# Seven block products for the receptance matmul, three input buffers, and a residual added by accumulating DMA

**Trace summary.** One profiled execution on the slowest core, in us unless ns is written; L12 is line 12 of the kernel. 1 busy time (PEld: TensorE's weight loads), 2 busy tenths in 40 slices (PEclk: granted clock), 3 DMA queues, 4 the chain that ended last, 5 costly groups with the idle time before them and its releaser, 6 DMA issues. The chain is left out here.

```text
span 3601.0 us, 84335 instructions
## 1 busy us (share of the span) xinstructions
PE 3476.2 (97%) x27796; PEld 2878.3 (80%) x27796; DVE 2640.7 (73%) x5834; ACT 2385.3 (66%) x4170; POOL 2061.1 (57%) x1830
## 2 busy tenths in 40 slices
PE   5999999999999999999999999978999999999999
PEld 4788888888888888888888888857777777777777
DVE  6787878787877777787878787757666666666664
ACT  3778788777787877778778777764444444444443
POOL 3676777777676767677777767662333333333333
PEclk9999999999999999999999999988999999999999
DMA  4544353444444444435354444331111111111111
GB/s 131 134 120 143 112 146 117 142 120 137 124 136 122 133 130 126 137 117 146 112 144 119 141 118 139 108 108 49 57 60 57 61 56 62 55 63 53 64 52 47
DMA packets 412454, 377.84 MB, mean 105 GB/s; under 512 B 31857, under 2 KB 326897, under 8 KB 412402
## 3 DMA queue, kind: packets, MB, share of 16 engines
q1 hardware_dynamic: 412402, 377.16, 35.0%
HBM read 242.30 MB, written 134.22 MB: 105 GB/s over the span
## 5 line engine op out<-in xcount | busy, mean ns | idle before, releaser
L398 POOL TENSOR_TENSOR probs_lo<-probs,probs_hi 128x512 f16<-128x512 f32 x1024 | 1182.5, 1163 | 587.7 <-ACT probs L457 587.5
L450 ACT ACTIVATE probs_hi<-bank,exp_scale 128x512 f16<-128x512 f32 x1024 | 702.8, 686 | 242.3 <-PE bank L863 229.2
L457 ACT ACTIVATE probs<-bank,exp_scale 128x512 f32<-128x512 f32 x1024 | 705.3, 689 | 85.7 <-POOL probs_lo L398 85.7
L763 DVE TENSOR_REDUCE row_max<-bank 128x2 f32<-128x512 f32 x1024 | 665.5, 682 | 9.0 <-PE bank L904 8.7
L1226 POOL TENSOR_TENSOR tanh_r<-tanh_r,y_sb 128x512 f32<-128x512 f32 x128 | 201.8, 1585 | 598.3 <-DVE tanh_r L1345 594.0
L904 PE MATMUL bank<-k_stack,q_stack 96*128 96x256 f16 x2048 | 397.6, 276 | 8.4 <-DVE row_max L763 6.0
L863 PE MATMUL bank<-q_stack,k_stack 97*128 97x256 f16 x2048 | 394.2, 273 | 2.4 <-DMA q_stack<-max_row 1.5
L885 PE MATMUL bank<-v_sb,probs_hi 128*128 128x65 f16 x2048 | 319.8, 196 | 44.8 <-POOL probs_lo L398 36.7
L1237 ACT ACTIVATE kact<-bank 128x512 f32<-128x512 f32 x128 | 76.6, 598 | 415.6 <-PE bank L1395 415.6
L885 PEld LDWEIGHTS bank<-v_sb,probs_hi 128*128 128x128 f16 x2048 | 196.9, 96 | 179.3 <-issue 77.4
L934 PE MATMUL bank<-ctx_hi,wk_hi 128*128 128x256 f32 x1024 | 311.6, 304 | 10.9 <-POOL ctx_lo L407 10.9
(11 more groups left out here) (166 smaller groups left out, 10711.9 us busy)
## 6 DMA issues: line engine op xcount, KB each, us to landing
k_stack<-parts_dram SPq DMA_DIRECT2D x384, 128.0 KB, 2.8
q_stack<-parts_dram SPq DMA_DIRECT2D x384, 128.0 KB, 2.8
ctx_raw<-in_ctx_t SPq DMA_DIRECT2D x64, 512.0 KB, 4.2
x_sb<-in_x SPq DMA_DIRECT2D x128, 256.0 KB, 3.1
parts_dram<-parts_k SPq DMA_DIRECT2D x128, 256.0 KB, 2.9
parts_dram<-parts_q SPq DMA_DIRECT2D x128, 256.0 KB, 2.5
res<-in_x SPq DMA_DIRECT2D x128, 256.0 KB, 2.8
x_dram<-res SPq DMA_DIRECT2D x128, 256.0 KB, 2.8
```

The lines of the kernel that those rows point to most:

```text
L398: nc.gpsimd.tensor_tensor(probs_lo[u % HALVES][:, :, :], probs[u % 2][:, :, :], probs_hi[u % HALVES][:, :, :], ALU.subtract).then_inc(prob ...
L450: nc.scalar.activation(probs_hi[u % HALVES][:, :, :].rearrange("p a t -> p (a t)"), st_bank[u % 2][:, :], ACT.Exp, scale=exp_scale[:, n % ...
L457: nc.scalar.activation(probs[u % 2][:, :, :].rearrange("p a t -> p (a t)"), st_bank[u % 2][:, :], ACT.Exp, scale=exp_scale[:, n % 2:n % 2 ...
L763: nc.vector.tensor_reduce(row_max[:, u, :], s_bank[u % 2][:, :].rearrange("p (j t) -> p j t", j=T), AX.X, ALU.max).then_inc(max_ready, 1)
```

**Starting point.**

| | before |
|---|---|
| median of 3 runs | 3606.27 us |
| the profiled execution's time / its span | 3602.97 us / 3601.0 us |
| PE, PEld busy, share of the span | 97%, 80% |
| DVE, ACT, POOL busy, share of the span | 73%, 66%, 57% |
| mean granted TensorE clock | 0.991 of full |

**Reference program.**

```python
x = x + tanh(g_xattn) * xattn(layernorm(x), ctx, ctx, ...)   # 64 x 256 x 512, 16 heads of 32
xn = layernorm(x)
x_prev = shift xn by one token (zero ahead of the first)
xr = mu_r * xn + (1 - mu_r) * x_prev
xk = mu_k * xn + (1 - mu_k) * x_prev
r = sigmoid(xr @ W_r.T)                       # the receptance
k_act = square(relu(xk @ W_k.T))
out = x + tanh(g_ffn) * r * (k_act @ W_v.T)
```

**Change tried.** In the channel-mix pass the receptance product of 512 tokens by 512 features by 512 outputs is computed as a two by two block product by seven products of 256 x 256 x 256 in place of eight. Each is 12 matmuls of 256 columns (two token blocks, two chunks of features, three parts). VectorE makes the sums of the left side (four operations a step) and joins the products (five); the sums of the weights are made once, on GpSimd, at the end of attention. Normalising and the upper part of the keys' input move from VectorE to ScalarE, squaring from GpSimd to ScalarE; the shifted mixing reads the transposes' banks in PSUM, and the copy xt is gone. There are three input buffers in place of two. Attention writes to the output tensor itself, the pass reads that, and the residual is added by two accumulating DMAs a step from GpSimd's queue; GpSimd's additions and the stores on SyncE's queue are gone. The mix weights get memory of their own.

```diff
-            def receptance(s, n, j):
-                if j == 0:
-                    pe.wait_ge(r_lo, C * (s + 1))
-                if n > 0 or j >= 2:
-                    pe.wait_ge(tanh_ready, T * s + j - 1)
-                token_product("r", m_hi["r"], m_lo["r"], r_bank[j % 2], j).then_inc(r_psum, 1)
+            def receptance(s, n, product):
+                index = [p for p, _ in LEFT].index(product) + 1
+                pe.wait_ge(r_lo, 7 * s + index)
+                if product == 1 and n > 0:
+                    pe.wait_ge(tanh_ready, T * s)
+                if product == 2:
+                    pe.wait_ge(r_copied, s + 1)
+                if product == 7:
+                    pe.wait_ge(r_joined, 5 * s + R12_FIRST)
+                if product == 5:
+                    pe.wait_ge(relu_ready, C * (s + 1))
+                if product == 4:
+                    pe.wait_ge(r_joined, 5 * s + R22_FIRST)
+                if product == 3:
+                    pe.wait_ge(r_joined, 5 * s + R22_DONE)
+                bank = r_psum_bank({1: 0, 2: 0, 6: 1, 7: 1, 4: 1, 5: 2, 3: 2}[product])
+                fresh = product in (1, 6, 5)
+                i = product - 1
+                for j in range(2):
+                    at = slice(j * P, (j + 1) * P)
+                    for f in range(2):
+                        hi, lo = m_hi["r"][:, i, f, at], m_lo["r"][:, i, f, at]
+                        for k, (left, right) in enumerate(((hi, w_hi), (hi, w_lo), (lo, w_hi))):
+                            last = nc.tensor.matmul(bank[:, j, :], left, right["r"][:, RIGHT[i], f, :], ...
...
-                for j in range(C):
+                for c, products in enumerate(((1,), (6, 2), (7, 5), (4, 3))):
                     if has(n):
-                        receptance(s, n, j)
+                        for i in products:
+                            receptance(s, n, i)
                     if has(n + 1):
-                        transposes(s + 1, n + 1, j)
+                        transposes(s + 1, n + 1, c)
...
# GpSimd
-                        nc.gpsimd.tensor_tensor(tanh_r[:, j, :], tanh_r[:, j, :], x_sb[n % 2][j][:, :], ALU.add)\
-                            .then_inc(out_ready, 1)
+            def residual(s, half):
+                pool.wait_ge(product_ready, T * s + 2 * half + 2)
+                dst = out[2 * s + half, :, :].rearrange("(j p) d -> p j d", p=P)
+                pool.dma_start(dst, tanh_r[:, 2 * half:2 * half + 2, :], accum_op=ALU.add).then_inc(out_sent[half], DMA_INC)
...
# ScalarE, the new order of a step
+                if has(n):
+                    relu(s, n, 0)
+                    square(s, n, 0)
+                    left_hi(s, n, 3)
+                    square_hi(s, n, 0)
                 if has(n + 1):
+                    normalise(s + 1, n + 1, 0)
+                    normalise(s + 1, n + 1, 1)
+                if has(n):
+                    relu(s, n, 1)
+                    square(s, n, 1)
+                if has(n + 1):
+                    normalise(s + 1, n + 1, 2)
+                    normalise(s + 1, n + 1, 3)
+                if has(n):
+                    left_hi(s, n, 4)
+                    square_hi(s, n, 1)
+                    relu(s, n, 2)
+                    square(s, n, 2)
+                    left_hi(s, n, 5)
+                    left_hi(s, n, 6)
+                    square_hi(s, n, 2)
+                    relu(s, n, 3)
+                    square(s, n, 3)
+                    copy_first(s)
...
```

More of the change, by code:

```diff
@@ L86, in attention_pass @@
         q_stack_odd = sb("q_stack1", [P, H, S], F16)
+        mix_raw = over(("mix_k", "mix_r"))
         raw |= {n: sb(f"{n}_raw", [P, C, D], F32) for n in "vo"}
[L88 to L91, removed]
+        w_hi, w_lo = ({n: early[f"w{n}_{half}"] for n in "qkv"} for half in ("hi", "lo"))
+        w_hi["o"] = sb("wo_hi", [P, C, D], F32R)
+        w_lo["o"] = sb("wo_lo", [P, C, D], F32R)
+        xn_hi, xn_lo, parts_k = early["xn_hi"], early["xn_lo"], early["parts_k"]
         parts_q = sb("parts_q", [P, C, 2, S], F16)
         ctx_hi = [sb(f"ctx_hi{i}", [P, C, S], F32R) for i in range(2)]
+        mix_raw |= over(("mix_v",))
         ctx_lo = [sb(f"ctx_lo{i}", [P, C, S], F32R) for i in range(2)]
+        mix_sums = over(("mix_sums",))["mix_sums"][:, :, :].rearrange("p i (a d) -> p i a d", a=2)
         q_stack = [sb("q_stack0", [P, H, S], F16), q_stack_odd]
@@ L261, in split_lo, with mix_quarters, quarter, split_mix_hi @@
                                            op1=ALU.subtract).then_inc(done, 1)
+        def mix_quarters(n):
+            def quarter(rows, columns):
+                return mix_raw["mix_" + n][:, 2 * rows:2 * rows + 2, columns * D // 2:(columns + 1) * D // 2]
+            return quarter
+        def split_mix_hi(n, done):
+            hi = mix_weights["hi"][n]
+            if n != "r":
+                nc.scalar.activation(hi[:, :, :], mix_raw["mix_" + n][:, :, :], ACT.Copy).then_inc(done, 1)
+                return
+            for out, src in receptance_parts(hi):
+                last = nc.scalar.activation(out, src, ACT.Copy)
+            last.then_inc(done, 1)
+        def split_mix_lo(n, done):
+            hi, lo = mix_weights["hi"][n], mix_weights["lo"][n]
+            if n != "r":
+                nc.vector.tensor_tensor(lo[:, :, :], mix_raw["mix_" + n][:, :, :], hi[:, :, :].bitcast(F32),
+                                        ALU.subtract).then_inc(done, 1)
+                return
+            for (out, src), (upper, _) in zip(receptance_parts(lo), receptance_parts(hi)):
+                last = nc.vector.tensor_tensor(out, src, upper.bitcast(F32), ALU.subtract)
+            last.then_inc(done, 1)
+        def receptance_parts(to):
+            raw = mix_raw["mix_r"][:, :, :]
+            return ((to[:, 0:2, :, :].rearrange("p i a d -> p (i a) d"), raw[:, :, 0:D // 2]),
+                    (to[:, 2, :, :], mix_quarters("r")(1, 1)), (to[:, 3:7, :, :], mix_sums))
         def scored(n, k):
@@ L380, in load_mix_weights @@
                     sp.dma_start(dst[:, :], src).then_inc(mix_small_in, DMA_INC)
[L381 to L386, removed]
+                sp.wait_ge(w_lo_ready["v"], 1)
+                sp.wait_ge(w_lo_ready["o"], 1)
+                for n in "rk":
+                    sp.dma_start(mix_raw["mix_" + n][:, :, :], chunks(mix_weights[n])).then_inc(mix_in[n], DMA_INC)
                 sp.wait_ge(v_psum, 2 * B)
@@ L437, in step, with receptance_sums @@
                         probs_rest(s - 2, n - 2, k)
+                if n == B + 1:
+                    receptance_sums()
+            def receptance_sums():
+                quarter = mix_quarters("r")
+                pool.wait_ge(mix_in["r"], DMA_INC)
+                pool.wait_ge(st_psum, H * (B - 1))
+                for i, a, b in ((1, quarter(0, 1), quarter(0, 0)), (3, quarter(1, 1), quarter(0, 1)),
+                                (2, quarter(1, 1), mix_sums[:, 1, :, :]), (0, quarter(1, 0), mix_sums[:, 2, :, :])):
+                    if i in (2, 0):
+                        pool.wait_ge(mix_summed, 1 if i == 2 else 3)
+                    nc.gpsimd.tensor_tensor(mix_sums[:, i, :, :], a, b, ALU.subtract).then_inc(mix_summed, 1)
             run(pool, step)
@@ L1122, in sem @@
             return scope.enter_context(nc.semaphore(name))
-        x_sb = [[sb(f"y{i}_sb{j}", [P, D], F32) for j in range(T)] for i in range(2)]
+        x_sb = [[sb(f"y{i}_sb{j}", [P, D], F32) for j in range(T)] for i in range(3)]
         stats = sb("stats_f", [P, T, 6], F32)
@@ L1140, in channel_mix_pass @@
         kv_bank = psum[0:4]
-        r_bank = psum[4:6]
+        r_bank = psum[4], psum[5], psum[3]
         t_bank = psum[6:8]
-        zeroed = sem("zeroed")
-        x_in = [[sem(f"y{i}_in{j}") for j in range(T)] for i in range(2)]
+        x_in = [[sem(f"y{i}_in{j}") for j in range(T)] for i in range(3)]
         ln_step = sem("ln_step_f")
         rstd_ready = sem("rstd_ready_f")
+        centre_ready = sem("centre_ready_f")
         xn_ready = sem("xn_ready_f")
@@ L1163, in channel_mix_pass @@
         r_psum = sem("r_psum")
+        r_copied = sem("r_copied")
+        r_joined = sem("r_joined")
         tanh_ready = sem("tanh_ready")
@@ L1166, in channel_mix_pass, with tokens, quarter, after @@
         product_ready = sem("product_ready")
-        out_ready = sem("out_ready")
-        out_sent = [sem(f"out_sent{j}") for j in range(T)]
+        out_sent = [sem(f"out_sent{half}") for half in range(2)]
         FIRST_STEADY = 2
-        LAST_STEADY = STEPS - 2
-        assert (LAST_STEADY - FIRST_STEADY) % 2 == 0
+        LAST_STEADY = STEPS - 3
+        assert (LAST_STEADY - FIRST_STEADY) % 3 == 0
         def run(eng, step):
             for s in range(-1, FIRST_STEADY):
[L1177 to L1180, removed]
+                step(s, s, s // 3)
+            with eng.Fori(0, (LAST_STEADY - FIRST_STEADY) // 3) as i:
+                for j in range(3):
```

(214 more changed lines are left out.)

120 lines of the change are left out of this document (72 added, 48 removed).

**Estimate beforehand.** TensorE was taken to bound the channel-mix pass: 1.3 us a step saved on matmuls, less 0.5 to 1 us of new waits, leaves 0.3 to 0.8, 10 to 25 us in all: 3588 us, range 3555 to 3630 us.

**After the run.** Change in run time: -0.23%.

The time fell from 3606.35 us (median of 10 runs) to 3598.45 us (10 runs, 3593.84 to 3601.11), a ratio of 0.9977 with a 95% interval of 0.9967 to 0.9986: 7.9 us. The forecast was 18 us. The profiled execution took 3597.88 us, its span 3596.2 us, 4.8 us less than the span before.

The account below looks back on a forecast made before the run.

Parts of the forecast that it names:

- TensorE bounds the pass, and half the columns cost just over half the time: Channel-mix pass: TensorE busy 543.84 of 550 us; matmuls 0.118 us apart against 0.234, so the receptance saves 1.3 us a step.
- TensorE waits for product 6 and for the copy of the first product, 0.5 to 1 us a step: Channel-mix step: a few tenths for product 6, about half a microsecond for the copy, a little for the last join.
- The wait forecast for the last join: Channel-mix step: TensorE waits a little for the last join, within the 0.5 to 1 us of new waits.
- 0.3 to 0.8 us a step should remain: Channel-mix step: the gain left of 1.3 us after the new waits, 10 to 25 us in all.
- The forecast's own two terms: Channel-mix step: 1.3 us saved on receptance matmuls, less some 0.5 to 1 us of new TensorE waits.
- Start and end of the pass change by a few us: Both ends of the channel-mix pass: a change of a few us.
- The accumulating DMAs have most of a step to land: Channel-mix output: accumulating DMAs have most of a step to land; the additions and stores they replace free no time.
- The strongest way to the other side: Channel-mix step: hops between products cost 2.3 us against 1.3 given back; 3638 us; chance of slower by over 0.2%: 0.32.

**Why the steady step came out as forecast, partly by luck, and the ends of the pass did not.**

- **TensorE bounds the pass, and half the columns cost just over half the time: right.** With one product more in every step, and no other work, the kernel took 3643.3 us and not 3598.5, 1.45 us a step for 12 matmuls. The forecast was 1.3 us a step for the matmuls saved; 84 x 0.119 against 48 x 0.234 is 1.2.
- **TensorE waits for product 6 and for the copy of the first product, 0.5 to 1 us a step: right in the places, a little low.** The trace after has just these two, and the starts of the matmuls put them at 0.63 and 0.51 us, 1.14 in all. The wait forecast for the last join showed only when two operations, the upper part for product 6 and the copy, were made earlier on ScalarE: then the joins were waited for, the step fell by 0.31 us, and the kernel took 3584.8 us.
- **0.3 to 0.8 us a step should remain: it was 0.61, but partly by luck.** The step went from 35.97 to 35.36 us, 17.6 us in 29 steps. The forecast's own two terms, as measured, leave less than 0.1 us (1.2 less 1.14). The rest is a term that was not in the sum: TensorE's wait for the normalised input, 0.59 us a step in the kernel before, went away. Two misses cancelled.
- **"Start and end of the pass change by a few us": this step failed.** It was let into the sum as nothing, and it was 10.7 us: 3.0 between the passes, and 7.7 while the pass fills and at its end. By TensorE's own matmuls, the filling (first load to the second step) cost 6.3 us and the stretch behind the last matmul 3.4, less 2.0 that the shorter steps within these stretches gave. This is the main cause of the outcome: the steady steps gave 17.6 us, the ends took 10.7 back, and of the forecast 18 us 6.9 remained in the profiles (without the attention pass) and 7.9 in the medians.
- **What made the ends dear.** Between the passes, sums and lower parts of seven weight blocks (5.1 us on VectorE and not 2.3) stand ahead of the additions that the last stores wait for. In the first step GpSimd's inverse deviation, which normalising needs, comes late, 12.7 us behind the first key matmul where it is 4.65 in later steps, and the normalising and the upper part for product 6 stand behind it on ScalarE: TensorE waits 2.48 us for the input, where it waited 1.08, and 2.77 for product 6, where the receptance had no wait, and the matmuls behind that run 0.213 us apart, the granted clock being at 0.50 of full. At the end, the last accumulating DMA is waited for: 7.25 us from VectorE's last product to the end and not 3.86. With GpSimd's addition and the plain store put back, and all else as after the change, the kernel took 3593.6 us, and 2.6 us of the end came back.
- **"The accumulating DMAs have most of a step to land": right for 31 steps and not for the last,** which has nothing behind it. GpSimd's additions were indeed not on the path: putting them back left the step at 35.34 us, where it was 35.36.
- **The strongest way to the other side, 2.3 us a step for the hops from ScalarE over VectorE to TensorE:** it didn't come, the loss was 1.14. But with an eighth product computed in the new order a step took 0.84 us more than in the old one.

The lengths of the stretches between the passes and of the filling are measured. Why they are longer is read from the traces, and no run changed these parts alone.

**What to carry to other kernels.**

A saving per step times the number of steps is one part of the sum; the other is what the new scheme does once (more weight blocks to split, a longer chain before the first result, a slower last transfer), and it is priced from the trace where one pass passes into the next, as the step is from the trace of a step. When an algorithm trades multiplications for additions on other engines, look at each engine's order for what the bounding engine waits for first: here two operations moved ahead on ScalarE brought 13.6 us (some 10 of them by the trace), and the whole change 7.9. An accumulating DMA that saved an addition off the critical path saved nothing here, and the last one cost 2.6 us at the end. And a wait is priced by the starts of the instructions around it: the one that went was 0.36 us by its bracket and 0.59 by the starts.

**What the runs showed of the hardware.**

A 512 KB accumulating DMA landed in 6.3 us (median) where a plain store of the same 512 KB, to the same place, landed in 2.8, and its issue held GpSimd for 1.2 us. The Trainium skill, DMA: Bandwidth & Descriptors, section Anatomy of one DMA, has a fit for DMAs on GpSimd's path, 2.0 us plus the bytes divided by 436e3, which makes an estimate of 3.2 us for this size; the accumulating transfer into DRAM took twice that, and the measurement decides. From 2500 to 3000 us the granted clock stayed at full through waits of 0.4 us, twice in every step; in the first step it was 0.50 behind waits of 2.48 and 2.77 us.
